# Experts stage: each group's last output products interleaved with the next group's first hidden products, with two sets of output banks

**Profile.** How to read it: one execution, slowest core, us unless ns; L and a number is a source line. 1 busy time by engine, 2 the same in 40 slices (tenths; PEclk the granted TensorE clock), 3 DMA queues, 4 the chain that set the end, 5 groups by cost and what they waited for, 6 DMA issues and landing times. The chain is left out here.

```text
span 3429.0 us, 92941 instructions
## 1 busy us (share of the span) xinstructions
PE 3000.6 (88%) x28905; PEld 2101.3 (61%) x29070; DVE 2233.0 (65%) x4836; ACT 1760.1 (51%) x3413; POOL 1124.4 (33%) x2246
## 2 busy tenths in 40 slices
PE   3999999999999420899999999969997988999998
PEld 2777777777777310566666666646664975555554
DVE  3888888888888696222222222237774338999997
ACT  1666666666666255222222222215552338888886
POOL 3233333333333177111011100017775802333333
PEclk7999999999999655999999999979998999999999
DMA  3555555555555132322122221114332653322232
GB/s 97 145 147 150 145 148 143 146 145 144 146 146 142 35 122 100 87 74 68 49 74 70 74 62 50 50 46 107 105 106 80 150 129 81 90 87 86 86 92 62
DMA packets 429021, 348.76 MB, mean 102 GB/s; under 512 B 197459, under 2 KB 404310, under 8 KB 428886
## 3 DMA queue, kind: packets, MB, share of 16 engines
q1 hardware_dynamic: 356342, 244.19, 27.5%
q0 software_dynamic: 16096, 48.25, 4.8%
q10 hardware_dynamic: 56448, 54.54, 4.7%
HBM read 164.73 MB, written 142.77 MB: 90 GB/s over the span
## 5 line engine op out<-in xcount | busy, mean ns | idle before, releaser
L1274 PE MATMUL d_hb<-d_tT,d_w 128*128 128x512 bf16 x1820 | 450.2, 382 | 145.3 <-DMA d_tT<-parts 107.6
L1332 DVE SCALAR_TENSOR_TENSOR d_hT<-d_hb,d_hT 128x512 bf16<-128x512 f32 x320 | 220.9, 692 | 541.8 <-ACT d_hT L1312 541.8
L1312 ACT ACTIVATE d_hT<-d_hb 128x512 bf16<-128x512 f32 x320 | 190.9, 597 | 548.0 <-PE d_hb L1274 547.2
L1286 PE MATMUL d_yb<-d_w,d_hT 128*128 128x256 bf16 x3840 | 460.7, 273 | 0.0
L1286 PEld LDWEIGHTS d_yb<-d_w,d_hT 128*128 128x128 bf16 x3840 | 376.8, 98 | 96.2 <-issue 0.8
L1274 PEld LDWEIGHTS d_hb<-d_tT,d_w 128*128 128x128 bf16 x1920 | 185.5, 98 | 329.2 <-issue 122.2
L786 DVE TENSOR_REDUCE a_negm<-a_s 128x8 f32<-128x1024 f32 x256 | 312.2, 1220 | 93.6 <-PE a_s L531 93.4
L687 ACT ACTIVATE a_pT<-a_st,a_maddT 128x1024 f32<-128x1024 f32 x256 | 285.1, 1114 | 3.0 <-PE a_st L545 1.8
L1896 PE MATMUL h_bank<-h_xT,h_wf 128*128 128x512 bf16 x960 | 251.1, 382 | 27.2 <-DMA h_xT<-parts 17.2
L1908 PE MATMUL h_bank<-h_wp,h_hT 128*128 128x256 bf16 x2048 | 265.1, 273 | 0.7 <-DVE h_hT L2117 0.7
L1908 PEld LDWEIGHTS h_bank<-h_wp,h_hT 128*128 128x128 bf16 x2048 | 200.3, 98 | 78.1 <-DVE h_hT L2117 1.0
(11 more groups left out here) (291 smaller groups left out, 6308.3 us busy)
## 6 DMA issues: line engine op xcount, KB each, us to landing
stacked<-a_stg SPq DMA_DIRECT2D x256, 128.0 KB
a_qst<-stacked SPq DMA_DIRECT2D x128, 192.0 KB
a_kst<-stacked SPq DMA_DIRECT2D x128, 192.0 KB
parts<-a_zeros SPq DMA_DIRECT2D x128, 160.0 KB
eout<-d_ys ACTq DMA_DIRECT2D x40, 512.0 KB
xres<-x SPq DMA_DIRECT2D x128, 128.0 KB, 2.8
a_cin<-ctx SPq DMA_DIRECT2D x128, 128.0 KB, 2.7
stacked<-a_stg ACTq DMA_DIRECT2D x128, 128.0 KB
```

Source lines behind the costliest of these rows:

```text
L1274: mm = pe.matmul(bank[:, 0:G], w1[:, ep, wp, c * FF + f * P:c * FF + (f + 1) * P], tT[:, p, tp, c, :], start=k == 0, stop=k == 5)
L1286: mm = pe.matmul(yb[s][:, 0:D], hT[:, f % RING, hp, s * P:(s + 1) * P], w2[:, ep, wp, f * D:(f + 1) * D], start=f == 0 and hp == 0 and wp ...
L1312: act.activation(hT[:, f % RING, 0, :], hb[f % 2][:, 0:G], ACT.Relu).then_inc(hh, 1)
L1332: dve.scalar_tensor_tensor(hT[:, f % RING, 1, :], hb[f % 2][:, 0:G], 0.0, hT[:, f % RING, 0, :], ALU.max, ALU.subtract).then_inc(hl, 1)
```

**Starting point.**

| what | value |
|---|---|
| time, median of 3 runs | 3427.88 us (3427.45 to 3435.11) |
| the profiled execution's own time | 3430.59 us |
| its span in the profile | 3429.0 us |
| TensorE busy | 3000.6 us, 88% |
| VectorE busy | 2233.0 us, 65% |
| ScalarE busy | 1760.1 us, 51% |
| mean granted TensorE clock | 0.943 of full speed |

**Task.**

```python
t = x.reshape(-1, D)
cap = int(1.25 * B * S / E)
disp = jnp.zeros((E * cap, D), t.dtype).at[flat].add(t * kept[:, None].astype(t.dtype))
ein = disp.reshape(E, cap, D)
h = jax.nn.relu(jnp.einsum('ecd,edf->ecf', ein, W1))
eout = jnp.einsum('ecf,efd->ecd', h, W2).reshape(E * cap, D)
```

**Modification.** TensorE's order at a group's end becomes: hidden product 0 of the next group, output product 6, hidden product 1 of the next group, output product 7; the following group then goes on with its hidden product 2. The wait for the next group's tokens and weights (`begin`) moves ahead accordingly. ScalarE and VectorE make the next group's first two high and low parts before they copy the outputs of the group that ends. The four output banks become two sets of two, used by alternate groups; a bank holds two blocks of 128 tokens, and each engine copies one whole bank (512 elements) in one instruction instead of two halves. The first output product of a group waits for the copies of the group before the last one only. The loop makes one turn fewer, and its last turn is written out behind it.

The diff:

```diff
--- before.py
+++ after.py
@@ -1210,7 +1210,7 @@
     hT = sb("hT", [P, RING, 2, G], BF16)
     ys = sb("ys", [P, SC, D])
     hb = [psum(f"hb{i}") for i in range(2)]
-    yb = [psum(f"yb{s}") for s in range(SC)]
+    yb = [psum(f"yb{i}") for i in range(4)]
     wl, wc, wsplit = sem("w_loaded"), sem("w_high"), sem("w_split")
     rl = [sem("rows_loaded0"), sem("rows_loaded1")]
     hmm, hh, hl, used, ysd, ysa, stored = (sem(x) for x in (
@@ -1218,9 +1218,15 @@
 
     def groups(eng):
 
-        with eng.Fori(0, E // 2) as j:
+        with eng.Fori(0, E // 2 - 1) as j:
             for i in range(2 * ng):
                 yield 2 * ng * j + i, i, j
+        j = E // 2 - 1
+        for i in range(2 * ng):
+            yield 2 * ng * j + i, i, j
+
+    def out_of(p, s):
+        return yb[2 * p + s // 2][:, s % 2 * D:(s % 2 + 1) * D]
 
     with nc.Block() as block:
 
@@ -1276,66 +1282,89 @@
                         k += 1
                 mm.then_inc(hmm, 1)
 
-            def back(q, ep, f):
+            def back(q, ep, p, f):
                 pe.wait_ge(hl, q * FC + f + 3)
                 if f == 0:
                     pe.wait_ge(ysa, q + 1)
                     pe.wait_ge(ysd, q + 1)
                 for s in range(SC):
                     for hp, wp in ((0, 0), (0, 1), (1, 0)):
-                        mm = pe.matmul(yb[s][:, 0:D], hT[:, f % RING, hp, s * P:(s + 1) * P],
+                        mm = pe.matmul(out_of(p, s), hT[:, f % RING, hp, s * P:(s + 1) * P],
                                        w2[:, ep, wp, f * D:(f + 1) * D],
-                                       start=f == 0 and hp == 0 and wp == 0, stop=f == FC - 1 and hp == 1)
+                                       start=f == 0 and hp == 0 and wp == 0 and s % 2 == 0,
+                                       stop=f == FC - 1 and hp == 1 and s % 2 == 1)
                 mm.then_inc(used, 1)
 
+            def begin(i, j):
+                if i % ng == 0:
+                    pe.wait_ge(wsplit, 2 * (2 * j + i // ng) + 2)
+                pe.wait_ge(rl[i % 2], 64 * (ng * j + i // 2 + 1))
+
             pe.sem_inc(used, RING)
+            begin(0, 0)
+            for f in range(2):
+                hidden(0, 0, 0, f)
             for q, i, j in groups(pe):
                 ep, p = i // ng, i % 2
-                if i % ng == 0:
-                    pe.wait_ge(wsplit, 2 * (2 * j + ep) + 2)
-                pe.wait_ge(rl[p], 64 * (ng * j + i // 2 + 1))
-                for f in range(FC + 2):
-                    if f < FC:
-                        hidden(q, ep, p, f)
-                    if f >= 2:
-                        back(q, ep, f - 2)
+                for f in range(2, FC):
+                    hidden(q, ep, p, f)
+                    back(q, ep, p, f - 2)
+                if not last(q, E * ng, 1):
+                    begin(i + 1, j)
+                for f in range(2):
+                    if not last(q, E * ng, 1):
+                        hidden(q + 1, (i + 1) // ng % 2, (i + 1) % 2, f)
+                    back(q, ep, p, FC - 2 + f)
 
         @block.scalar
         def _(act):
-            act.sem_inc(ysa, 1)
+            def high_part(q, f):
+                act.wait_ge(hmm, q * FC + f + 1)
+                act.wait_ge(used, q * FC + f + 1)
+                act.activation(hT[:, f % RING, 0, :], hb[f % 2][:, 0:G], ACT.Relu).then_inc(hh, 1)
+
+            act.sem_inc(ysa, 2)
             act.sem_inc(stored, 16)
 
+            for f in range(2):
+                high_part(0, f)
             for q, i, j in groups(act):
-                for f in range(FC):
-                    act.wait_ge(hmm, q * FC + f + 1)
-                    act.wait_ge(used, q * FC + f + 1)
-                    act.activation(hT[:, f % RING, 0, :], hb[f % 2][:, 0:G], ACT.Relu).then_inc(hh, 1)
+                for f in range(2, FC):
+                    high_part(q, f)
+                if not last(q, E * ng, 1):
+                    for f in range(2):
+                        high_part(q + 1, f)
                 act.wait_ge(used, RING + (q + 1) * FC)
                 act.wait_ge(stored, 16 * q + 16)
-                for s in range(0, SC, 2):
-                    cp = act.activation(ys[:, s, :], yb[s][:, 0:D], ACT.Copy)
-                cp.then_inc(ysa, 1)
-                act.wait_ge(ysa, q + 2)
-                act.wait_ge(ysd, q + 2)
+                act.activation(ys[:, 0:2, :].rearrange("p s d -> p (s d)"), yb[i % 2 * 2][:, :], ACT.Copy
+                               ).then_inc(ysa, 1)
+                act.wait_ge(ysa, q + 3)
+                act.wait_ge(ysd, q + 3)
                 act.dma_start(K.eout[bass.ds(q * G, G), :].rearrange("(s p) d -> p s d", p=P), ys[:, :, :]
                               ).then_inc(stored, 16)
             act.wait_ge(stored, 16 * (E * ng + 1))
 
         @block.vector
         def _(dve):
+            def low_part(q, f):
+                dve.wait_ge(hh, q * FC + f + 1)
+                dve.scalar_tensor_tensor(hT[:, f % RING, 1, :], hb[f % 2][:, 0:G], 0.0, hT[:, f % RING, 0, :],
+                                         ALU.max, ALU.subtract).then_inc(hl, 1)
+
             dve.sem_inc(hl, 2)
-            dve.sem_inc(ysd, 1)
-
+            dve.sem_inc(ysd, 2)
+
+            for f in range(2):
+                low_part(0, f)
             for q, i, j in groups(dve):
-                for f in range(FC):
-                    dve.wait_ge(hh, q * FC + f + 1)
-                    dve.scalar_tensor_tensor(hT[:, f % RING, 1, :], hb[f % 2][:, 0:G], 0.0, hT[:, f % RING, 0, :],
-                                             ALU.max, ALU.subtract).then_inc(hl, 1)
+                for f in range(2, FC):
+                    low_part(q, f)
+                if not last(q, E * ng, 1):
+                    for f in range(2):
+                        low_part(q + 1, f)
                 dve.wait_ge(used, RING + (q + 1) * FC)
                 dve.wait_ge(stored, 16 * q + 16)
-                for s in range(1, SC, 2):
-                    cp = dve.tensor_copy(ys[:, s, :], yb[s][:, 0:D])
-                cp.then_inc(ysd, 1)
+                dve.tensor_copy(ys[:, 2:4, :].rearrange("p s d -> p (s d)"), yb[i % 2 * 2 + 1][:, :]).then_inc(ysd, 1)
 
 
 def combine_and_correlate(nc, ctx, K):
```

**Predicted.** TensorE was taken to set the pace in the experts stage, with gaps only at 39 group ends. Ordinary ends, 22 to 33 us, plus turns, 6 us, gave 28 to 39, about 34 us: 3394 us, range 3384 to 3410.

**After the run.** New time over old: 0.9889, so faster.

| | median | runs | ratio to before |
|---|---|---|---|
| before | 3428.78 us | 3427.45 to 3435.11 us, 4 runs | |
| after | 3390.72 us | 3387.82 to 3395.35 us, 4 runs | 0.9889, 95% interval 0.9877 to 0.9900 |

A forecast was written before the change was run, and what follows sets the result against it.

The forecast's parts named there:

- The output banks: At a group's end, output copies no longer hold TensorE, since the next group writes other banks; no separate size given.
- ScalarE's load behind the end: Chunk 2's relu queues behind copies and store, 1.8 us on ScalarE; some 0.6 us late against 2.3 us slack, no new wait.
- the token transposes: In the experts stage, they keep 22 us to land and need under 10.
- The way to a slower kernel: Copies, waits and store's issue hold ScalarE 4 us, not 1.8; TensorE stalls 1.2 us every end; 3440 us; slower 0.03.
- The ends: At 36 ordinary group ends, TensorE's wait for chunk 0's relu goes: 0.6 to 0.9 us each, 22 to 33 us.
- The lower bound: Low end of the ordinary ends' saving: 0.6 us each, 22 us, from TensorE's 24.3 us of VectorE waits in 39.
- The turns: At three loop turns, TensorE's 2.0 us wait for VectorE goes, 6 us in all; the 2.6 us of issue stays.

**Why the prediction was right.**

Predicted were 3394 us, with a range of 3384 to 3410, by a saving of about 34 us; measured were 3390.72 us, 38.1 us less (ratio 0.9889, interval 0.9877 to 0.9900).

**The main cause.** Before, TensorE stood still at the end of every group of 512 tokens, because the next group's hidden product 2 needs the relu of its chunk 0, and that relu came late: ScalarE first copied the finished group's outputs and issued their store, and TensorE had nothing else between hidden products 0 and 2 than hidden product 1. The change puts the relus of the next group's first two chunks ahead of the copies, and puts an output product of the old group behind each of the two hidden products. In the trace a group with an ordinary end took 21.46 to 21.84 us before and takes 20.84 us after, the time of its products. That is 26.2 of the 38.7 us by which the stage got shorter; 12.2 us come from the turns of the loop.

**The two orders belong together.** With TensorE's old order put back alone, the kernel took 3415.2 us: hidden product 1 covers most of relu and low part, but 0.29 us stay at every ordinary end, and at the two turns of the loop ScalarE's 5.2 and 5.9 us from its store to its next relu stall TensorE by 3.4 and 4.2 us. By the time that is no faster than the kernel before with nothing but the last turn written out, 3413.6 us. The traces of the two do differ: ScalarE's and VectorE's new order gains 11.2 us at the ordinary ends and loses 3.9 us at the turns as long as TensorE keeps the old one, and the stage is 7.4 us shorter. But the trace of the kernel with the last turn written out is that of its slowest execution (3421.9 us), so what that order gains alone stays open. With ScalarE's and VectorE's old order put back alone, the kernel took 3538.1 us, 111 us more than before the change, since the relu then stands behind copies that wait for a product which TensorE does later. An ordinary end cost 0.73 us in the mean before (26.2 us in 36); the new order of ScalarE and VectorE leaves 0.29 us of it, and the interleaved products take that away and shorten the turns. The merging of each engine's two copies into one was not tried alone; it made them 0.06 to 0.07 us shorter (0.66 to 0.60 us on ScalarE, 0.76 to 0.69 us on VectorE), and after the change no matmul waits for them.

**The output banks.** The prediction said that the copies no longer hold TensorE because the next group writes other banks. That step was wrong in its reason. Before the change, too, no matmul waited for the copies: TensorE's waits in the stage were 24.3 us for VectorE's low parts and 8.3 us at the turns, and none for a copy. With a single set of two banks the kernel took 3387.0 us (ratio 0.9881, interval 0.9864 to 0.9897), no slower than with two sets: the copies end 0.3 us before the first output product needs the bank, because hidden product 2 stands in between. The order frees the banks in time, not the second set.

**ScalarE's load behind the end.** The prediction put copies and store's issue at 1.8 us on ScalarE and the relu of chunk 2 some 0.6 us late against 2.3 us of slack, so no new wait. The trace shows copies at 1705.38 and that relu at 1706.86, 1.5 us, about 0.3 us late (1.76 us behind the start of its hidden product, where chunk 0's relu came after 1.49 us), and no matmul of the stage waits for VectorE any more. Nor does one behind the stage's first wait for the token transposes, which by the prediction had 22 us to land. The way to a slower kernel, a ScalarE held for 4 us at each end, did not come about at ordinary ends. At the turns of the loop it is there, 4.4 us from the store's issue to the next relu, and the interleaved order covers it but for 0.23 us, which a weight load waits at the second turn:

```profile
1814.94 1.09 ACT L1324 ACTIVATE d_hT<-d_hb 128x512 bf16<-128x512 f32 x2 [4.77 <-issue]
...
1816.32 0.98 PEld L1280 LDWEIGHTS d_hb<-d_tT,d_w 128*128 128x128 bf16 x6 [0.23 <-DVE d_hT L1351]
```

**The ends.** 22 to 33 us were predicted for the 36 ordinary ends, at 0.6 to 0.9 us each; 26.2 us were measured, 0.73 us each. The lower bound was a lucky one. It came from TensorE's 24.3 us of waits for VectorE in 39, which contain 4.4 us of the turns; without them the 36 ordinary waits have a mean of 0.55 us. A group lost some 0.17 us more than its wait (0.62 us where the trace shows 0.45 us of idle), and that made up for it.

**The turns, the term that was mis-sized.** 6 us were predicted for three turns (a 2.0 us wait for VectorE at each), with 2.6 us of issue staying at all three. Measured are 12.2 us. The change makes one turn fewer and writes the last one out, and the prediction passed over that: the third turn's whole 6.3 us went, idle time, wait and lower clock together, and leaving the loop cost nothing. The other two turns went from 11.5 to 5.7 us: their waits for VectorE went (0.38 us at the first, not 2.0, and 2.05 us at the second), TensorE's issue fell from 3.02 and 2.74 to 2.05 and 1.52 us, where the prediction had left it as it was, and the lower clock followed one of them and no longer both. Why the issue got shorter is not shown. The total came out at the upper end of the predicted 28 to 39 us, since 6 us more than forecast came from the turns.

With the last turn written out and nothing else changed, the kernel before took 3413.6 us, 13 us less than before (ratio 0.9955, interval 0.9939 to 0.9972), so by the medians about a third of the full change's gain is there already. In the one trace of that kernel, of its slowest execution, 5.7 us come from the turn and 3.4 us from shorter ends in the written-out part, while the two remaining turns cost 3.1 us more; where the rest of the 13 us comes from stays open. The shorter ends are not a gain on top of the full change, whose ends cost nothing in the loop either.

A turn is a gap in which TensorE waits for no data: the traces mark its 1.52 to 3.02 us as issue, and ScalarE's first relu behind a turn comes 4.4 to 5.9 us after its last store. The Trainium skill, page "Runtime: NRT & Kernel Launch", section "Instruction fetch mechanics", says that a taken branch whose target is not in the current fetch window must load the target's instructions by DMA before execution goes on. The trace agrees in so far as the gap is there at each turn that jumps and absent where the loop falls through (products without a gap around 2021 us). Among the DMA packets of the trace after, one instruction queue (q14) has two packets of 8 KB at 1813.1 and 1815.7 us, around ScalarE's first relu behind the second turn at 1814.9, and none from 2003.9 to 2127.3 us, where the loop falls through; which engine that queue serves is not shown.

**What to carry to other kernels.**

Where a pipeline starts anew at each tile, look at what the first consumer of the new tile stands behind on its own engine: a copy and a store's issue ahead of it cost TensorE 0.6 to 1.0 us per tile here, and the repair needs the order of all the engines, since ScalarE's and VectorE's order alone was no faster than the written-out turn alone (3415.2 and 3413.6 us), and TensorE's alone lost 111 us. Work of the old tile laid between the first products of the new one covers that latency and nearly all of ScalarE's pause at a turn of the loop; TensorE's own 1.5 to 2.1 us there stay. A loop of few turns is worth a trial with its last turn written out: that alone took 13 us off here. Before a second set of banks is given out, see in the trace whether the copies end after the next write is due; here they ended 0.3 us before.

**What the runs showed of the hardware that was not expected.**

A turn of the loop costs more on ScalarE than on TensorE: in the trace after the change TensorE stands still for 1.52 us, ScalarE goes from its store's issue at 1810.52 to its next relu at 1814.94. What a turn costs in all depends on the clock behind it. The windows around the first and the second turn after the change (length, busy us with counts by engine, granted clock, DMA share, GB/s):

```profile
1597.00:1607.00 10.00, 7.95 (x43) 4.55 (x42) 2.29 (x4) 1.79 (x3) 6.87 (x3) 0.83 0.30 74
1808.00:1819.00 11.00, 9.48 (x68) 6.35 (x67) 3.22 (x5) 2.88 (x5) 6.88 (x3) 1.00 0.38 78
```

After 2.05 us of idle time the granted clock of the stretch is 0.83, part of it at the lower level of 1.2 GHz, and the turn costs 3.90 us in all; after 1.52 us it stays at 1.00, 2.4 GHz, and the turn costs 1.82 us. The length of the gap does not decide it: in the kernel with a single set of output banks the two turns left TensorE idle for 1.59 and 2.07 us, the clock stayed at 1.00 behind both, and they cost 1.87 and 2.24 us:

```profile
1594.00:1604.00 10.00, 8.41 (x57) 5.29 (x56) 2.67 (x4) 2.28 (x4) 6.88 (x3) 1.00 0.33 71
1804.00:1815.00 11.00, 8.93 (x62) 5.80 (x60) 2.77 (x4) 2.62 (x5) 6.88 (x3) 1.00 0.44 75
```

So gaps of nearly the same length, 2.05 and 2.07 us, went with turns of 3.90 and 2.24 us; no run here shows what decides it. The Trainium skill, page "TensorE: Matmul & The Clock Gate", Part 1, says that the clock has these two levels and follows how busy the array has been. The trace after agrees on the two levels: a chunk's six hidden products take 2.49 us behind the first turn and 1.47 us behind the second.

Written-out code also ran the same group ends faster than the loop: 21.16 to 21.23 us a group against 21.46 to 21.83, with the same work. In the loop the values that ScalarE waits for and the address of its store depend on the loop's counter, in the written-out turn they are constants; that this is the reason was not tried.
